# Row tiles 2 and 3 loaded within the edge GRU's loop, node scores from six more columns of the projection, projection and sums in one block

### What is the reference?

```python
def gat_head(h, node_adj, edge_adj, W, a):
    hW = h @ W
    hp = (node_adj > 0).astype(hW.dtype) @ hW
    hm = (node_adj < 0).astype(hW.dtype) @ hW
    e_plus = leaky_relu(concatenate([hp, hm], axis=1) @ a, 0.2)[:, 0]
    e_minus = leaky_relu(concatenate([hm, hp], axis=1) @ a, 0.2)[:, 0]
    att = where(edge_adj > 0, e_plus[None, :], -9e15)
    att = where(edge_adj < 0, e_minus[None, :], att)
    return softmax(att, axis=1) * edge_adj @ hW
# both adjacencies have their diagonal cleared
node_support = node_adj_norm @ h
edge_output = gru_cell(node_support, h, edge weights)
edge_support = mean of the three heads
node_output = gru_cell(edge_support, h, node weights)
return de[:, None] * edge_output + dn[:, None] * node_output
```

### What was edited?

Row tiles 2 and 3 are loaded behind the third and the sixth edge store of the GRU's loop instead of at the start of the attention stage. The projection multiplies each tile by 390 columns, `gW` and `va` beside each other, and ScalarE copies the six scores and the 384 projected columns apart; the separate products of six columns are dropped, and the transposes come ahead of the wait for the weights. The two blocks become one: for tile 0 the node product comes ahead of the mask sums, and the first mask waits for the end of the projection, for the split scores and for the store of the transpose. The core of the diff:

```diff
-                    xT = masked
...
-                            sp.wait_ge(x_kept, 32)
...
-                            pe.wait_ge(s_in, 48)
-                            for h in range(HEADS):
-                                last = nc.tensor.matmul(ps[:, 7, 2 * h:2 * h + 2], gWT[:, h * D:(h + 1) * D],
-                                                        ga[:, 2 * h:2 * h + 2], start=True, stop=True)
-                            last.then_inc(s_va, 1)
-                            pe_transposes(pe, x, s_tr, s_ev)
-                            pe.wait_ge(s_ev, NT // 4)
-                            pe.wait_ge(s_vac, 1)
-                            for t in range(NT):
-                                last = nc.tensor.matmul(ps[:, 6, t * 6:t * 6 + 6], xT[:, t * P:(t + 1) * P], va[:, :],
-                                                        start=True, stop=True)
-                            last.then_inc(s_u, 1)
...
-                            act_evacuates(act, xT, s_tr, s_ev)
-                            for t in range(NT):
-                                act.wait_ge(s_hw, t + 1)
-                                nc.scalar.copy(hW[:, t * 384:(t + 1) * 384], ps[:, 2 + t % 4, 0:384]).then_inc(s_hwe, 1)
...
                 with ExitStack() as cp:
+                    xT1 = masked
+                    x_kept, xT_kept, s_split = sem("x1_kept"), sem("xT1_kept"), sem("scores_split")
                     at = 0
                     small = []
+                    for width in (HEADS * D, 2 * HEADS, HEADS * D, 2 * HEADS, NT * 2 * HEADS):
                         small.append(row[:, at:at + width])
                         at += width
+                    gW, va, gWT, ga, u = small
+                    WIDE = HEADS * D + 2 * HEADS
+                    gWv = row[:, 0:WIDE]
+                    s_pin, s_ptr, s_pev, s_va, s_vac, s_u, s_hw, s_hwe, s_pc = [sem(f"proj_{k}") for k in (
                         "in", "tr", "ev", "va", "vac", "u", "hw", "hwe", "chain")]
+                    def proj_sync(sp):
+                        sp.dma_start(gW[:, :], t_in["gat_W"]).then_inc(s_pin, 16)
+                        sp.dma_start(gWT[:, :], t_in["gat_WT"]).then_inc(s_pin, 16)
+                        sp.dma_start(ga[:, :], t_in["gat_a"]).then_inc(s_pin, 16)
+                        for i in range(RING):
+                            sp.dma_start(ring[i][:, :], adjT[i]).then_inc(s_blk[i], 16)
+                        sp.dma_start(x_dram, x[:, :]).then_inc(x_kept, 16)
+                        sp.wait_ge(s_pev, NT // 4)
+                        sp.dma_start(xT_dram, xT1[:, :]).then_inc(xT_kept, 16)
+                    def proj_tensor(pe):
+                        pe_transposes(pe, x, s_ptr, s_pev)
+                        pe.wait_ge(s_pin, 48)
+                        for h in range(HEADS):
+                            last = nc.tensor.matmul(ps[:, 7, 2 * h:2 * h + 2], gWT[:, h * D:(h + 1) * D],
+                                                    ga[:, 2 * h:2 * h + 2], start=True, stop=True)
+                        last.then_inc(s_va, 1)
+                        pe.wait_ge(s_vac, 1)
+                        for t in range(NT):
+                            if t % 4 == 0:
+                                pe.wait_ge(s_pev, t // 4 + 1)
+                            if t >= 4:
+                                pe.wait_ge(s_hwe, t - 3)
+                            nc.tensor.matmul(ps[:, 2 + t % 4, 0:WIDE], xT1[:, t * P:(t + 1) * P], gWv,
+                                             start=True, stop=True).then_inc(s_hw, 1)
+                    def proj_scalar(act):
+                        act_evacuates(act, xT1, s_ptr, s_pev)
+                        for t in range(NT):
+                            act.wait_ge(s_hw, t + 1)
+                            nc.scalar.copy(u[:, t * 6:t * 6 + 6], ps[:, 2 + t % 4, 384:WIDE]).then_inc(s_u, 1)
+                            nc.scalar.copy(hW[:, t * 384:(t + 1) * 384], ps[:, 2 + t % 4, 0:384]).then_inc(s_hwe, 1)
+                    def proj_vector(dve):
+                        link = Chain(dve, s_pc)
+                        dve.wait_ge(s_va, 1)
+                        nc.vector.tensor_copy(va[:, :], ps[:, 7, 0:6]).then_inc(s_vac, 1)
+                        link(nc.vector.memset(pcol[:, :], 0.0))
+                        for h in range(HEADS):
+                            last = nc.vector.memset(p3[:, :, KROWS * h + PARTS:KROWS * h + 2 * PARTS], 1.0)
+                        link(last)
+                        link(nc.vector.memset(raw[:, :], 0.0))
+                        dve.wait_ge(s_blk[0], 16)
+                        off_diagonal(ring[0][:, 0:P]).then_inc(s_dz, 1)
+                        dve.wait_ge(s_u, NT)
+                        u3 = u[:, :].rearrange("p (t k) -> p t k", k=6)
+                        for k in range(PARTS):
+                            part = usp3[:, :, 6 * k:6 * k + 6]
+                            if k == PARTS - 1:
+                                nc.vector.tensor_copy(part, u3).then_inc(s_split, 1)
+                                continue
+                            link(nc.vector.tensor_copy(part, u3))
+                            link(nc.vector.tensor_tensor(u3, u3, part, ALU.subtract))
...
                     def sums_vector(dve):
                         def masks(t, u, r, signed):
                             dve.wait_ge(s_blk[u], r * 16 + 16)
-                            d = ring[u][:, bass.ts(t, P)]
-                            off_diagonal(d).then_inc(s_dz, 1)
+                            if not (isinstance(t, int) and t == 0):
+                                d = ring[u][:, bass.ts(t, P)]
+                                off_diagonal(d).then_inc(s_dz, 1)
                             dve.wait_ge(s_dz, t + 1)
+                            if isinstance(t, int) and t == 0:
+                                dve.wait_ge(s_split, 1)
+                                dve.wait_ge(s_hw, NT)
+                                dve.wait_ge(xT_kept, 16)
                             wait_from(dve, s_pn, t - 1)
                             nc.vector.tensor_scalar(pos[u % 2][:, :], ring[u][:, :], 0.0, None,
                                                     ALU.is_gt).then_inc(s_pos, 1)
...
                         def mask_sums(t, u, r, signed):
                             pe.wait_ge(s_blk[u], r * 16 + 16)
                             wait_from(pe, s_pnr, t - 1)
+                            if isinstance(t, int) and t == 0:
+                                pe.wait_ge(s_split, 1)
+                                pe.wait_ge(s_hwe, NT)
                             sides = ((pos[u % 2], s_pos), (neg[u % 2], s_neg))[:2 if signed else 1]
                             for m, (mask, ready) in enumerate(sides):
                                 pe.wait_ge(ready, t + 1)
...
                             ns_product(pe, t, u, u % 2)
                         def both(t, u, r, signed):
+                            if isinstance(t, int) and t == 0:
+                                node_sums(t, u)
                             mask_sums(t, u, r, signed)
-                            node_sums(t, u)
+                            if not (isinstance(t, int) and t == 0):
+                                node_sums(t, u)
                         def ending(signed):
                             for t in range(NT - RING, NT):
...
                             nc.scalar.copy(nsT[:, bass.ts(t, P)], ps[:, u % 2, 0:P]).then_inc(s_nsr, 1)
                         def both(t, u, r, signed):
+                            if isinstance(t, int) and t == 0:
+                                keep_node_sums(t, u)
                             keep_mask_sums(t, u, r, signed)
-                            keep_node_sums(t, u)
+                            if not (isinstance(t, int) and t == 0):
+                                keep_node_sums(t, u)
                         def ending(signed):
                             for t in range(NT - RING, NT):
...
                     def open_sync(sp):
                         sp.wait_ge(s_pn, NT)
+                        sp.wait_ge(x_kept, 16)
                         sp.dma_start(wih, t_in["edge_WihT"]).then_inc(s_in, 16)
                         sp.dma_start(whh, t_in["edge_WhhT"]).then_inc(s_in, 16)
                         sp.dma_start(braw, t_in["edge_b"].rearrange("a (k p) -> p (a k)", p=P),
...
                             sp.dma_start(edge_dram[:, q * 512:(q + 1) * 512], ns_group(q)).then_inc(s_dn, 16)
                             if q + 3 < GROUPS:
                                 hidden(q + 3)
+                            if q in (2, 5):
+                                u = q // 3
+                                sp.wait_ge(s_nm, (u + 1) * HEADS)
+                                sp.dma_start(row[:, u * N:(u + 1) * N],
+                                             adj[(2 + u) * P:(3 + u) * P, :]).then_inc(s_row[u], 16)
```

(43 more changed lines are left out.)

### What did one profiled run look like?

How to read it: one execution, slowest core, us unless ns; L and a number is a source line. 1 busy time by engine, 2 the same in 40 slices (tenths; PEclk the granted TensorE clock), 3 DMA queues, 4 the chain that set the end, 5 groups by cost and what they waited for, 6 DMA issues and landing times. The chain is left out here.

```text
span 2670.0 us, 51902 instructions
## 1 busy us (share of the span) xinstructions
PE 2465.1 (92%) x21453; PEld 2248.6 (84%) x21453; DVE 1608.8 (60%) x2395; ACT 1201.3 (45%) x1341; POOL 739.4 (28%) x920
## 2 busy tenths in 40 slices
PE   4799979999769999999999999769999999999999
PEld 4789959998369999999999999359999995447999
DVE  5884423334769999999999995644444551002343
ACT  4764130001747888888888885345443210000000
POOL 1553000003156556566566550450000000000000
PEclk8999979999979999999999999889999999999999
DMA  9695546766343433433433421447888878887885
GB/s 371 227 336 182 225 195 241 263 255 264 111 167 130 176 142 129 185 134 137 182 128 147 173 98 36 153 163 245 274 263 284 286 285 305 308 309 281 303 299 191
DMA packets 115235, 572.72 MB, mean 215 GB/s; under 512 B 9856, under 2 KB 68768, under 8 KB 84768
## 3 DMA queue, kind: packets, MB, share of 16 engines
q1 hardware_dynamic: 110496, 568.81, 58.2%
q10 hardware_dynamic: 4608, 2.10, 0.3%
HBM read 535.08 MB, written 35.80 MB: 214 GB/s over the span
## 5 line engine op out<-in xcount | busy, mean ns | idle before, releaser
L1231 PE MATMUL banks<-hW,region 128*128 128x128 f32 x6144 | 770.5, 279 | 0.0
L1231 PEld LDWEIGHTS banks<-hW,region 128*128 128x128 f32 x6144 | 718.1, 192 | 0.0
L886 POOL TENSOR_SCALAR row<-row 128x1024 f32<-128x1024 f32 x128 | 358.8, 2811 | 511.0 <-DMA row<-in_adj_dram 505.6
L1178 DVE SCALAR_TENSOR_TENSOR region<-banks,region 128x1024 f32<-128x1024 f32 x384 | 452.2, 1216 | 24.3 <-ACT banks L1271 22.1
L1271 ACT ACTIVATE banks<-banks 128x1024 f32<-128x1024 f32 x384 | 382.1, 1007 | 129.1 <-PE banks L1221 127.5
L854 DVE CUSTOM_DVE_ANT_0 region<-row,ebc 128x4096 f32<-128x4096 f32 x96 | 426.1, 4439 | 2.0 <-DMA ebc<-e_spill 2.0
L864 ACT ACTIVATE region<-region,stats 128x4096 f32<-128x4096 f32 x96 | 355.5, 3703 | 0.0
L1221 PE MATMUL banks<-mrow,prow 128*128 128x128 bf16 x3072 | 235.1, 220 | 46.7 <-DVE region L1178 45.0
L1719 PE MATMUL banks<-xw_ones,wgt 128*128 128x129 f32 x2048 | 253.4, 276 | 11.8 <-DVE wgt L2001 11.8
L1719 PEld LDWEIGHTS banks<-xw_ones,wgt 128*128 128x128 f32 x2048 | 238.5, 191 | 17.0 <-DVE wgt L2001 15.5
L1221 PEld LDWEIGHTS banks<-mrow,prow 128*128 128x128 bf16 x3072 | 199.5, 98 | 59.0 <-DVE region L1178 53.6
(11 more groups left out here) (268 smaller groups left out, 2639.0 us busy)
## 6 DMA issues: line engine op xcount, KB each, us to landing
blk<-in_adjT_blk_dram SPq DMA_DIRECT2D x64, 2048.0 KB, 8.0
region<-in_adjT_blk_dram SPq DMA_DIRECT2D x58, 2048.0 KB, 7.9
row<-in_adj_dram SPq DMA_DIRECT2D x32, 2048.0 KB, 9.7
blk<-in_adj_dram SPq DMA_DIRECT2D x32, 2048.0 KB, 7.8
ebc<-in_adjT_blk_dram SPq DMA_DIRECT2D x27, 2048.0 KB, 8.0
cos_spill<-expd SPq DMA_DIRECT2D x48, 512.0 KB, 4.0
mirror<-cos_spill SPq DMA_DIRECT2D x48, 512.0 KB, 6.6
row<-in_adjT_blk_dram SPq DMA_DIRECT2D x7, 2048.0 KB, 9.0
```

The source lines that it names most:

```text
L886: nc.gpsimd.tensor_scalar(piece, piece, 0.0, None, ALU.is_equal).then_inc(s_mask, 1)
L1178: nc.vector.scalar_tensor_tensor(out=wgt[q % WGT][:, :], in0=ps[:, 2 * (q % BANKS):2 * (q % BANKS) + 2, :] .rearrange("p a c -> p (a c)"), ...
L1231: last = nc.tensor.matmul(ps[:, 6 + u, h * D:(h + 1) * D], wgt[q % WGT][:, k * P:(k + 1) * P], hW[:, (j * HEADS + h) * D:(j * HEADS + h + ...
```

### What were the times without the change?

| what | value |
|---|---|
| median of 3 runs | 2670.17 us |
| profiled execution, its own time | 2671.81 us |
| its span in the profile | 2670.0 us |
| TensorE matmuls busy | 2465.1 us (92%) |
| VectorE, ScalarE, GpSimd busy | 1608.8, 1201.3, 739.4 us |
| mean granted TensorE clock | 0.97 |
| load of 2048 KB into a column block, issue to landing, median | 8.0 us |
| projection matmuls (L641) | 23.67 us, from 367.81 to 391.48 |
| copies of the projection (L649), one every | 1.28 us at first, 0.645 us after the fourth |
| node products of the sums (L699), 24 of the tiles | 182.3 us, 7.6 us a tile |

### Did it help?

The kernel now needs 1.5% less time.

The changed kernel takes 2630.77 us, median of four runs (2629.46 to 2634.23), against 2670.24 us: 0.985 of the time before, 95% interval 0.9835 to 0.9866, 39.5 us less. Its profiled execution took 2629.46 us with a span of 2627.6 us.

The account below looks back on a forecast made before the run. The prediction took two stretches that no buffered work hides, at attention tile 0 and at the projection, as what the change acts on. Savings of 22.5 + 17 = 39.5 us took 2670.2 to 2631 us, range 2622 to 2642.

Parts of the forecast that it names:

- projection part: Projection and the sums behind it: wide products start earlier and idle time is filled, less 2.5 us charged; net 17 us saved.
- row part: Attention tile 0: row tile 2 loaded and masked during the GRU, so the second chunk starts near 736 instead of 758; 22.5 us saved.
- The stall behind the first weighted chunk: Attention tile 0: VectorE stands until row tile 2 is masked (758.04); next wait is column block 0's rest, 6 to 7 us.
- masking in the GRU's time is free: GRU's end: row 2's load lands near 707, masks end near 718 to 723, before VectorE asks at 729; no cost charged.
- Dropping the six-column products: Projection: TensorE's 11.15 us on separate six-column products, ahead of the wide ones, go.
- transposing ahead of the weight loads: Projection's start: transposes made before the weights arrive hide some 4 us more.
- Six more columns: Projection's wide products: six columns added to 384 cost about 0.4 us.
- What the prediction feared most: Projection and product: TensorE keeps the first wide products' clock throughout, some 25 us lost; with late row-2 masks near 2678; slower 0.02.
- The merge of the two blocks: Behind the projection: tile 0's node product fills 4.4 us idle; ScalarE's second copies and first mask's wait cost 2.5 us.
- Nothing downstream swallows an earlier start: Rest of the kernel: no slack absorbs an earlier start, so 22.5 and 17 us add to 39.5 us.

### Why the time was right while both of its terms were wrong

The prediction reached 2631 us as 22.5 us from the row loads plus 17 us from the projection, and the kernel takes 2630.77. The row loads alone, put into the kernel before, gave 15.7 us; the projection part alone, with the row loads put back to the attention's start, gave 22.9. The row part was 6.8 us too high and the projection part 5.9 too low; that the two cancelled is luck. The gain has two causes: rows masked ahead of their use (about 16 us), and a projection that starts and ends earlier and runs on into the sums (23 us, 2.8 of which lie in a later stretch whose cause stays open).

**The stall behind the first weighted chunk** was taken as row 2's load and masks, to be followed by the wait for the rest of column block 0. That held. From the first weighted chunk to the second it is 29.4 us before and 7.9 us after, and the new wait ends with that transfer. The transfer took 7.9 us where 6 to 7 were reckoned.

**The step that failed in the row part** is that masking in the GRU's time is free ("the masks end near 718 to 723, before VectorE asks"). They do end in time, 11.7 us before the first chunk is weighted, but they lengthen the GRU. From the second edge store to the last mix it takes 39.6 us without them and 43.8 us with them; with the loads kept in the loop and only the masks held back until the GRU is done it is 39.6 us again. About 2.1 us of it are VectorE operations of the fifth and sixth groups that took 1.15 or 1.52 us instead of 0.69. The rest lies in the last two groups: TensorE had stood 4.36 us and then ran at a granted clock of 0.52 for the six microseconds that follow, and VectorE waited 1.17 us for it. In the kernel before it stood 2.71 us there, with the masks held back 1.02, and the clock behind that was 1.00. The clock sets only a part: in two other kernels with the masks beside the GRU (the store of the transpose issued earlier, or two blocks kept) six microseconds there read 0.72, and the GRU still took 42.9 us. Of 21.5 us taken off the stall 17.3 remain by the trace. Holding the masks back wins nothing either (2629.4 us): they then end behind the first chunk, and VectorE waits 9.6 us for them.

The Trainium skill (SBUF — State Buffer, "SBUF: two separate sides") says that a VectorE operation with two SBUF inputs and a GpSimd operation that reads SBUF share a port pair by an exclusive lock: whichever starts first holds it for the whole instruction, and the other blocks. GpSimd's side agrees: a subtraction of 0.20 us took 4.38 while a VectorE score operation of 4.42 us ran, and the first of the four masks, begun during such an operation, took 6.27. VectorE's side does not: it lost at most 0.83 us at a time beside masks that take about 2.75 us each, and the measurement counts.

**Dropping the six-column products** was priced at their 11.15 us, and transposing ahead of the weight loads at 4. The first wide product came 15.8 us earlier after the stage's first load, against 15.2 reckoned, so their sum held.

**Six more columns** were charged 0.4 us; the projection and its copies took 2.4 us less. This term failed: it counted columns and left the clock out of the sum. Before, the granted clock was 1.00 behind the transposes, 0.63 through the six-column products and 0.55 over the first wide ones; now it is 1.00 from the first wide one. No run took the six-column products away alone. What the prediction feared most, a clock that stays low through the whole projection, did not come. ScalarE's second copy, 0.16 us a tile, did not hold TensorE up.

**The merge of the two blocks** was reckoned as 4.4 us of idle time filled less 2.5 us for ScalarE's second copy and for the first mask's wait for the transpose's store. By the trace 0.7 us of it shows from the last copy to tile 2's mask sums. Both sizes were off: without the wait that stretch is 6.4 us shorter than in the kernel before, and the waiting costs 5.8 us by the trace: with the store issued ahead of two of the ring loads the masks fell under the first product, the second ran at 7.39 us instead of 10.02, and the kernel took 2623.3 us. And with two blocks kept beside the shorter projection it took 2638.1 us: the first block then ends on the stores and TensorE stands 11.1 us. From the last copy to tile 2's mask sums it then takes 7.3 us more than in the kernel before, so without the merge that much of the 18.1 us by which the projection ends earlier would have been lost.

**"Nothing downstream swallows an earlier start"** held: 15.7 and 22.9 make 38.6 of the 39.5 us. But the stretch from tile 2's mask sums to the GRU's second edge store also became 2.8 us shorter, and the prediction had nothing there. It lies in the opening: in the kernel before VectorE's first score came 25.4 us after the GRU's first weight load was issued, in the changed kernel 21.9. The broadcast load ahead of it took 9.3 us against 6.7. In the kernel before and in the one with the row loads alone, an instruction fetch of 0.02 MB falls within that load; in the five with the new projection there is none. That fits, but it was not isolated, and stays open. By the trace, this term and the clock's are most of what lifted 17 us to 22.9.

### What carries over to other kernels?

A transfer issued earlier also moves the work that it releases: look at whose time that work now shares, and what the neighbours lose. A merged block is worth what its end used to wait for, and the first instruction behind it inherits that wait, so the transfer it needs should go ahead of those needed later. A total that comes out right says little about its terms; two kernels with one part each showed errors of 6 to 7 us that the sum had hidden.

### What did the runs show of the hardware?

Eleven microseconds in which TensorE was busy throughout with six-column products had a granted clock of 0.63, down from 1.00 just ahead of them, and the wide products behind them began at 0.55. Behind transposes, with the clock at 0.78 on the way, they began at 1.00. A stand of 3.0 us in two pieces between two products was followed by a product at 0.72, which took 10.02 us.

Over one stretch four masks of about 2.75 us on GpSimd lost 3.8 us beside VectorE, 3.5 of them in the first mask while a score operation of 4.42 us ran; VectorE's elementwise operations of 0.69 us lost 2.1 us in all.
